# Sorted experts: each job's transposition directly ahead of its own first products, and job 0 alone ahead of job 1

**Profiler page.** How to read it: one execution, slowest core, us unless ns; L and a number is a source line. 1 busy time by engine, 2 the same in 40 slices (tenths; PEclk the granted TensorE clock), 3 DMA queues, 4 the chain that set the end, 5 groups by cost and what they waited for, 6 DMA issues and landing times.

```text
span 506.3 us, 10062 instructions
## 1 busy us (share of the span) xinstructions
PE 386.7 (76%) x2969; PEld 318.7 (63%) x2970; DVE 380.2 (75%) x2223; ACT 262.1 (52%) x654; POOL 113.0 (22%) x144
## 2 busy tenths in 40 slices
PE   8799989993407566675838357999999989986995
PEld 4467766892207465555637256687888867663995
DVE  4973376897999999999999999953577641575673
ACT  3544537856384755556573835520345534443663
POOL 1400000010203122131304050000755100005775
PEclk9999998967555957575756657689999969996998
DMA  7900000000000000000000000013000000022320
GB/s 244 325 20 0 1 0 1 2 1 1 1 2 1 1 3 1 1 0 0 0 0 0 0 1 2 1 22 145 1 1 0 0 1 0 1 74 71 92 47 15
DMA packets 8175, 13.68 MB, mean 27 GB/s; under 512 B 2814, under 2 KB 5818, under 8 KB 7881
## 3 DMA queue, kind: packets, MB, share of 16 engines
q1 hardware_dynamic: 6857, 10.58, 6.3%
q0 software_dynamic: 1280, 2.64, 2.1%
HBM read 11.61 MB, written 2.11 MB: 27 GB/s over the span
## 4 chain that ended last, share of the span: by engine, by line
DVE 44%; PE 42%; issue 5%; ACT 4%; DMA 2%; POOL 0%; SPq 0%; DVEq 0%; POOLq 0%
DVE arena L1751 4%; DVE pk_iu L1765 4%; DVE pk_iu L1750 4%; DVE arena L1791 4%; PE PS L1539 3%; PE PS L1385 3%; DVE pk_raw L1742 3%; PE PS L1371 3%; PE PS L396 3%; DVE pk_raw L1758 3%; PE PS L1551 2%; DVE pk_cc L1814 2%; DVE arena L1799 2%; PE PS L1267 2%; DVE pk_c L1858 2%
## 5 line engine op out<-in xcount | busy, mean ns | idle before, releaser
L1253 PE MATMUL PS<-arena 128*128 128x48 bf16 x520 | 54.1, 284 | 61.3 <-ACT arena L851 61.3
L1253 PEld LDWEIGHTS PS<-arena 128*128 128x128 bf16 x520 | 52.6, 150 | 64.7 <-ACT arena L851 64.5
L1267 PE MATMUL PS<-wg,in_up 128*128 128x128 f32 (+1 forms) x192 | 45.9, 410 | 5.7 <-POOL wg L590 5.7
L1267 PEld LDWEIGHTS PS<-wg,in_up 128*128 128x128 f32 x192 | 39.5, 215 | 12.1 <-POOL wg L590 8.1
L847 ACT ACTIVATE arena<-eb,in_cols 128x256 bf16<-128x256 bf16 (+1 forms) x100 | 41.1, 499 | 1.0 <-DVE eb L1783 1.0
L851 ACT ACTIVATE arena<-arena 128x256 bf16<-128x256 bf16 (+1 forms) x100 | 31.9, 404 | 0.3
L651 POOL DMA_INDIRECT arena<-scratch_dram,jfrom x16 | 17.0, 1061 | 66.5 <-DVE jfrom L2126 61.9
L1186 PE MATMUL PS<-kbd,qt 128*128 128x256 f32 x56 | 23.6, 596 | 9.9 <-ACT qt L759 9.9
L574 POOL TENSOR_TENSOR pk_wn<-pk_wu,pk_wr 128x256 f32<-128x256 f32 x7 | 4.3, 618 | 109.8 <-DVE pk_wr L1870 96.3
L1750 DVE FIND_INDEX8 pk_iu<-pk_raw,arena 128x8 uint32<-128x64 f32 x128 | 28.1, 220 | 0.0
L590 POOL TENSOR_TENSOR wg<-wc,gelu 32x384 f32<-32x384 f32 (+1 forms) x24 | 22.9, 954 | 17.9 <-ACT wc L862 16.9
(11 more groups left out here) (310 smaller groups left out, 1009.1 us busy)
## 6 DMA issues: line engine op xcount, KB each, us to landing
in_mw<-in_mw_dram SPq DMA_DIRECT2D x1, 2576.0 KB
arena<-in_mw_dram SPq DMA_DIRECT2D x1, 2048.0 KB, 7.4
scratch_dram<-arena SPq DMA_DIRECT2D x2, 416.0 KB
arena<-in_pat_dram SPq DMA_DIRECT2D x1, 768.0 KB, 6.8
arena<-in_tokw_dram SPq DMA_DIRECT2D x1, 512.0 KB, 3.8
in_w<-in_w_dram SPq DMA_DIRECT2D x2, 256.0 KB, 4.1
in_uvw<-in_uvw_dram SPq DMA_DIRECT2D x1, 320.0 KB
in_qkv<-in_qkv_dram SPq DMA_DIRECT2D x1, 320.0 KB, 3.4
```

Of the source, the lines that this page charges most:

```text
L1253: last = pe.matmul(B[:, 4 + g // (n // 4), at:at + 48], bt(n)[:, k, :, :, g].rearrange("p j b -> p (j b)"), aw(n)[:, :, :, k, :].rearrange ...
L1267: last = pe.matmul(B[:, bank, 0:QUAD * n], L["up"][:, a, :], wg[:, :, 0:n, a, q], start=(a == 0 and q == 0), stop=(a == EA - 1 and q == PA ...
```

**Starting point.**

| | us |
|---|---|
| median of 3 runs | 506.54 |
| the profiled execution | 508.51 |
| its span | 506.3 |
| TensorE busy | 386.7 (76%) |
| VectorE busy | 380.2 (75%) |
| ScalarE busy | 262.1 (52%) |
| GpSimd busy | 113.0 (22%) |

**Computes.**

```python
router_logits = xf @ Wr + br
topk_logits, topk_idx = jax.lax.top_k(router_logits, TOP_K)      # TOP_K = 1
topk_gates = jax.nn.softmax(topk_logits, axis=1)
for e in range(E):                                               # E = 8
    h = jax.nn.relu(xf @ W1[e] + b1[e])                          # 128 -> 512
    oe = h @ W2[e] + b2[e]                                       # 512 -> 128
    mask = (idx_k == e)[:, None]
    out = out + jnp.where(mask, gate_k * oe, 0.0)
```

**Patch.** On TensorE, job 0's turn, first products and second products come first, then turn 1 and up 1; from there each job's turn stands directly ahead of its own first products, which are followed by the second products of the job before. ScalarE's order follows: job 0's ReLUs before the token copy of job 1, and in the loop the token copy of job j+1 before the ReLUs of job j. No instruction is added or removed.

```diff
             job_tokens(0)
-            job_tokens(1)
             act.wait_ge(sem("moe_sums"), 5)
             act.activation(jgate[:, :], B[0:JOB, 5, 0:JOBS], ACT.Copy).then_inc(sem("moe_gexp"), 1)
-            for j in range(JOBS):
+            job_hidden(0)
+            job_tokens(1)
+            for j in range(1, JOBS):
+                if j + 1 < JOBS:
+                    job_tokens(j + 1)
                 job_hidden(j)
-                if j + 2 < JOBS:
-                    job_tokens(j + 2)
...
             job_turn(0)
+            job_up(0)
+            job_down(0)
             job_turn(1)
-            job_up(0)
-            for j in range(JOBS):
-                if j + 2 < JOBS:
-                    job_turn(j + 2)
+            job_up(1)
+            for j in range(1, JOBS):
                 if j + 1 < JOBS:
+                    job_turn(j + 1)
                     job_up(j + 1)
                 job_down(j)
```

**Outcome.** The edit cost 2.2% of the run time.

The changed kernel takes 517.4 us (median of 4 runs, 516.4 to 520.97) against 506.25 us before (505.72 to 507.44): a ratio of 1.0224, 95% interval 1.0186 to 1.0262.

What follows compares the result with a forecast made beforehand. The prediction took TensorE to set the pace in the sixteen sorted-expert jobs, with VectorE's weight copies close behind. Its sum was 506.5 + 8.3 (hand-over) - 1.6 (start) = 513.2 us, range 510.0 to 518.0 us.

Steps and rivals of the forecast that it cites:

- the copy's hand-over lies on the path: Steady jobs: first products wait for ScalarE's copy of their turned tokens, starting near 487.79 instead of 487.17 us, 0.62 us a job.
- The rival: Job stage: hand-over adds only 0.1 us a job, 1.4 us, start returns 1.6 us: 506.3 us; chance within 0.3% 0.04.
- the hand-over costs 0.59 us a job: Steady jobs: 0.62 us exposed, less 0.03 us of vanished weight waits, about 0.59 us, fourteen times: +8.3 us.
- The return from ScalarE to TensorE: Steady jobs, from the token copy's end to the first products' start: estimated at 0.14 us.
- the start gains 1.6 us: First jobs: job 0's products run during the second gather's wait, -1.3 us; job 3's weight wait goes, about -0.3 us.
- A smaller term of the same step: Start of the job stage: an early wait for job 3's weights goes, about -0.3 us.
- the clock may rise late: Start of the job stage: the rise from half clock may come some jobs later, at over 1.5 us a job.
- the new loop will hold it: Steady jobs: TensorE, busy about 2.1 of 2.7 us, was expected to keep the full clock.

**Why the prediction was right about the direction and the range, and where its sum failed.**

**The outcome, and its main cause.** The kernel went from 506.25 to 517.4 us. The stage of the jobs, from the issue of the first gather to the issue of the last scatter, went from 42.7 to 43.2 us (three profiles) to 51.8 us (two profiles). The main cause is the hand-over that each job now exposes. A job's first products stand directly behind its own transposition (the turn), and ScalarE must copy the turned tokens to SBUF in between. At the full clock TensorE's distance from job to job grew from 2.09 to 2.53 us:

```profile
474.62 1.06 PE L1539 MATMUL PS<-arena 128*128 128x128 f32 x8
...
497.63 1.13 PE L1539 MATMUL PS<-arena 128*128 128x128 f32 x8
```

```profile
479.23 1.16 PE L1540 MATMUL PS<-arena 128*128 128x128 f32 x8 [0.37 <-ACT arena L1008]
...
507.03 1.16 PE L1540 MATMUL PS<-arena 128*128 128x128 f32 x8 [0.37 <-ACT arena L1008]
```

- before (upper rows), the first products of jobs 4 and 15, 11 jobs apart: 23.01 / 11 = 2.09 us;
- after (lower rows), the same ones: 27.80 / 11 = 2.53 us.

Fourteen jobs at 0.44 us, eleven of them measured, make 6.2 us. The second cause is TensorE's clock, which is at 1.2 GHz when the jobs begin and then rises to 2.4 GHz. In the changed kernel it rose three to four groups of products later (a group is the four first or the four second products of a job). With the first gaps of TensorE filled by products whose result nobody reads, the stage took 49.0 instead of 51.8 us, 2.8 us less. Together 6.2 + 2.8 = 9.0 us, against 8.6 to 9.1 us measured for the stage. This leaves nothing to speak of as a gain from running job 0's products earlier: with the gaps filled, the stage was still 5.8 to 6.3 us longer than before, about the price of the hand-overs alone.

**Each part alone.** With only the turns moved and the old start, the kernel took 513.13 us, a ratio of 1.011 (1.0072 to 1.0147), and its stage 48.3 us. With only job 0 sent ahead and the turns one job sooner, it took 508.7 us, a ratio of 1.0018 (0.9973 to 1.0064), no resolved difference, and its stage 44.0 us. In the stage the two parts cost 5.1 to 5.6 and 0.8 to 1.3 us, together 5.9 to 6.8 us, less than the 8.6 to 9.1 us of the whole. In the whole change the gaps of job 0 alone and those of the hand-overs follow each other while the clock is still low, and the 2.8 us that filling them gave back are of the size of what is missing. That the two sets of gaps add to each other in this way is argued from these sizes, not shown by a run of its own.

**Claim: the copy's hand-over lies on the path, because TensorE works in order. Right.** TensorE waits for the copy in all 16 jobs, 5.9 us in total, and at most 0.4 us at a time. The Trainium skill says in "Trainium Architecture — The Big Picture", section "Inside one NeuronCore", that each engine has its own instruction stream and that they meet only at semaphores. The trace agrees: products that needed nothing from this copy used to cover it, and with them gone the wait is bare. VectorE does not set the pace after the change: it now waits for second products in all 16 jobs, 17.1 us in total, where it had waited 7.7 us in nine of them. The rival, that the copy would cost only what it adds to waits that TensorE has anyway, fails on the same trace: of those 23.01 us before, TensorE was busy for 22.73 us, so there were hardly any waits to hide in.

**Claim: the hand-over costs 0.59 us a job, +8.3 us over fourteen jobs. Right mechanism, too large; the term measured 0.44 us, +6.2 us.** Two parts of the estimate were too long. The return from ScalarE to TensorE was put at 0.14 us; after, the copy starts at 504.17, takes 0.28 and ends at 504.45 us, and the products start at 504.50 us, 0.05 us later. And the copy now starts 0.31 us behind the start of the turn, not the 0.38 us of before. So the products start 0.64 us behind the turn instead of 0.19 us.

**Claim: the start gains 1.6 us, as job 0's products run while TensorE used to wait for the second gather. This step failed.** The work did move into the wait for the second gather: job 0's first products started 4.43 us after the first gather's issue (464.50 − 460.07), where it had been 6.98 us (466.26 − 459.28). But the estimate had job 0's second products end 7.9 us after that issue and job 1's first products 9.8 us after it. They ended at 9.0 and 11.7 us (469.11 − 460.07 and 471.75 − 460.07), where the old order had both done at 11.2 us (470.48 − 459.28): 0.5 us later instead of 1.3 us sooner. Two things were missing. The first is the gaps. The forecast end of job 0's second products, 467.2 us, is what two groups of 1.92 us directly behind the turn give (462.87 + 0.47 + 2 × 1.92 = 467.18); the gaps of 0.37 and 0.46 us ahead of them are not in it. The second is the clock: I let it rise at about the same moment as before. It did not. Before, TensorE ran without a gap from 465.99 us, and the stretch from 468 to 470 us already had a mean granted clock of 0.78. After, with gaps of 0.37 to 0.46 us ahead of four of the first five groups, the mean granted clock was still 0.50 from 474 to 476 us. The windows view (stretch, length, busy time of TensorE, of its weight loads, VectorE, ScalarE and GpSimd, granted clock, DMA share, GB/s), first of before, then of after:

```profile
468.00:470.00 2.00, 2.00 (x16) 2.00 (x15) 0.00 (x0) 1.69 (x7) 1.70 (x2) 0.78 0.45 129
```

```profile
468.00:470.00 2.00, 1.63 (x8) 1.23 (x7) 0.64 (x2) 0.28 (x1) 1.69 (x2) 0.50 0.46 121
...
474.00:476.00 2.00, 2.00 (x11) 1.93 (x10) 0.00 (x0) 0.00 (x0) 1.39 (x3) 0.50 0.51 111
476.00:478.00 2.00, 1.63 (x13) 1.30 (x12) 1.42 (x4) 1.31 (x5) 1.70 (x2) 0.93 0.44 121
```

A smaller term of the same step, 0.3 us for a wait of job 3 for its weights, did come true in kind: that wait (0.18 us) is gone. With the stage's 8.6 to 9.1 us less 6.2 us, the start came to +2.4 to +2.9 us instead of −1.6 us. The first and second products of job 0 are a chain in themselves: copy, products, ReLU, products. Alone on TensorE, each link leaves a gap.

**Claim: the clock may rise late, which is the risk upwards, but the new loop will hold it. Right on both.** The late rise was named as a risk and left out of the sum; it is what the filled gaps gave back, 2.8 us. Once up, the clock held in the new loop although TensorE was busy for only 13.52 of 16 us there. After:

```profile
484.00:500.00 16.00, 13.52 (x107) 12.10 (x108) 9.47 (x26) 8.71 (x34) 9.35 (x9) 1.00 0.15 34
```

The Trainium skill, in "TensorE: Matmul & The Clock Gate", section "Loop structure matters more than you think", says that the loop nest decides whether the products stay at the full clock, and gives as harmless a VectorE copy out of PSUM with the next products following at once. Here the copy is ScalarE's and TensorE waits for it, 0.37 us a job, and the trace still shows the steady loop at a granted clock of 1.00. Gaps of the same length were not harmless while the clock was still at 1.2 GHz, as the filled gaps show.

**The sum.** 513.2 us was forecast, with a range of 510.0 to 518.0 us, and 517.4 us was measured. The hand-over was 2.1 us too large, the start 4.0 to 4.5 us too small, so the errors partly cancelled in the stage: +6.7 us forecast, +8.6 to 9.1 us measured. That the time fell inside the range is in part luck: it lies 0.6 us below the upper bound, and four further runs of the same kernel had a median of 518.78 us, above it.

**What stays open.** The 2.1 to 2.6 us between the stage and the +11.15 us of the medians lie, as far as the profiles show, mostly ahead of the jobs, in unchanged code: the first gather's issue came at 457.27, 457.28 and 459.28 us in three profiles of before and at 458.77 and 460.07 us in two of after, 1.5 us apart in the mean. Single executions differ there with TensorE's clock: in the eight profiles, the mean granted clock between 60 and 80 us was 1.00 where the first gather was issued at 457.27 to 458.77 us, 0.91 where it was issued at 459.28 us, and 0.83 where it was issued at 460.07 to 463.32 us, and the changed kernel has been seen at 1.00 and at 0.83. But the lowest times of the two kernels (505.6 us of 26 runs, 516.4 us of 8) are 10.8 us apart too, more than the stage explains. Whether the change has a part in what happens ahead of the jobs was not tried.

**What to carry to other kernels.**

On an engine that works in order, let something independent stand between a producer and the consumer that needs another engine's answer: here one job's distance hid a copy of 0.28 us, and taking it away cost 0.44 us a job. Moving work forward into a wait at the half clock brought nothing here, as it left TensorE with gaps and the clock rose later, so look at what the reordered stretch does to the rise of the clock before counting the gain. Read the price of a hand-over from producer start to consumer start, for the same pair of engines, since a record's end is modelled.

**What the runs showed of the hardware that I had not expected.**

- With gaps of 0.37 to 0.46 us between groups of about 2 us, TensorE stayed at 1.2 GHz until over 12 us after its first turn (463.65 to 476 us). With five filling products of 512 columns, of which three ran before the rise, the full clock came in the third group of products. At the full clock, gaps of 0.37 us in every job did not bring it down (granted clock 1.00 from 484 to 500 us).
- The second gather of 128 rows took 3.93, 4.88 and 5.13 us from issue to landing in three profiles of the kernel before, and 3.28 us with only the turns moved, behind the same code. TensorE's wait for it moved by 1.24 us over the three profiles of before, and the stage's length by at most 0.45 us: where the products started sooner, more of them ran at the half clock.
- The hand-over from ScalarE to TensorE took 0.05 us from the copy's recorded end to the start of the first product.
